# Second LayerNorm by ScalarE with its columns in PSUM, routing weights in two fp16 parts, and up matmuls three units ahead of down

## The diff under test

- The second LayerNorm: variance, the Newton steps' intermediate and the mean are written to three small column groups in bank 7 of PSUM in place of SBUF; the order of factors in the Newton steps differs. VectorE makes `offset = -mean * root`, and ScalarE normalises (four Identity activations with scale and bias) where VectorE did.
- The rows of half 0 are turned at step 13 (was 14). TensorE issues three filler matmuls before it waits for them. The logits of half 0 go to bank 3, and wait for the high part alone. ScalarE loads the Sigmoid table right after it has normalised.
- ScalarE copies the low part of the turned probabilities in all steps (was from step 3 on); the weights' high parts are made at steps 8 to 11, and GpSimd makes the low parts of all units after its last attention step.
- Routing weights are two fp16 parts and a zero part in place of three bf16 parts, scaled by 16384, which the next factor takes back; the tile still has 96 rows.
- `LAG = 2`: `up(n + 3)` is issued ahead of `down(n)`; the product of gate and up waits in four h1 buffers, and the multiplication by the routing weights comes two units later on VectorE. Filler matmuls ahead of the turning of the routing weights: 1 call (was 5).

```diff
-        WHIGH, WLOW = {11: 0, 12: 1, 14: 2, 15: 3}, {14: 0, 15: 1}
-        LOW_ACT = 3
-        WAIT_FOR_W3 = 5
+        WHIGH = {8: 0, 9: 1, 10: 2, 11: 3}
+        LOW_ACT = 0
+        LAST_SHIFT = NT - 4
+        WAIT_FOR_ROWS = 3
+        WAIT_FOR_W2 = 1
         WPEAKS = 6
 ...
-        POST = {0: dict(proj=11, turn=14, logits=14.75, scored=15),
-                1: dict(proj=2, turn=7, logits=9, scored=9, w3=15)}
 ...
-        PER_OP_FIRST, PER_OP, PER_OP_END, PER_OP1 = 2, 5, 2, 3
+        POST = {0: dict(proj=11.5, normalise=13, turn=13, logits=14, scored=14),
+                1: dict(proj=2, normalise=6, turn=7, logits=9, scored=9, w2=15)}
 ...
+        PER_OP1, PER_OP_START = 3, 7
 ...
                     .then_inc(low_ready, 1)
-                if t in WLOW:
-                    pool.wait_ge(low_ready, t + 1)
-                    weights_low(WLOW[t])
-            for u in range(len(WLOW), UNITS):
+            for u in range(UNITS):
                 weights_low(u)
 ...
                 step = POST[hf]
+                if at == step["normalise"]:
+                    act.wait_ge(root_ready, hf + 1)
+                    for r in range(RL):
+                        i = nc.scalar.activation(xn2[:, hf, r], x1[:, hf, r], ACT.Identity, bias=offset[:, r:r + 1],
+                                                 scale=lny[:, r:r + 1])
+                    i.then_inc(xn2_ready, 1)
+                    if hf == 0:
+                        nc.scalar.activation(warm[:, 0:1], bias12[:, 0:1], ACT.Sigmoid)
                 if at == step["turn"]:
 ...
                     if hf:
-                        act.wait_ge(w3_ready, hf)
 ...
-                    logits = ps[:, MISC, 0:RL * NE].rearrange("p (r e) -> p r e", e=NE)
+                        act.wait_ge(w2_ready, hf)
 ...
+                    logits = ps[:, MISC if hf else 3, 0:RL * NE].rearrange("p (r e) -> p r e", e=NE)
                     nc.scalar.activation(gs[:, :, :], logits, ACT.Sigmoid).then_inc(gscore_ready, 1)
-                if at == step.get("w3", NT):
-                    act.wait_ge(w3T_psum, hf + 1)
-                    nc.scalar.copy(W3T[:, hf], ps[0:3 * NE, MISC, 0:TOK // 2].bitcast(BF16)).then_inc(w3T_ready, 1)
+                if at == step.get("w2", NT):
+                    act.wait_ge(w2T_psum, hf + 1)
+                    nc.scalar.copy(W2T[:, hf], ps[0:3 * NE, MISC, 0:TOK // 2].bitcast(F16)).then_inc(w2T_ready, 1)
 ...
                     evacuate_low(t, act, nc.scalar.copy)
-                if t == NT - 3:
-                    nc.scalar.activation(warm[:, 0:1], bias12[:, 0:1], ACT.Silu)
                 if t in WHIGH:
 ...
                 yield from after(i)
-                var, guess, y, t = lnv[:, 0:n], lni[:, 0:n], lny[:, 0:n], lnt[:, 0:n]
+                y = lny[:, 0:n]
+                var, t = small or (lnv[:, 0:n], lnt[:, 0:n])
+                guess = t.bitcast(I32)
+                if mean is not None:
+                    nc.vector.tensor_copy(mean, mv[:, 0:n, 0])
                 yield from after(nc.vector.tensor_scalar(var, mv[:, 0:n, 1], EPS, None, ALU.add))
 ...
                 for _ in range(3):
-                    yield from after(nc.vector.tensor_tensor(t, y, y, ALU.mult))
-                    yield from after(nc.vector.scalar_tensor_tensor(out=t, in0=t, scalar=-0.5, in1=var, op0=ALU.mult, op1=ALU.mult))
+                    yield from after(nc.vector.tensor_tensor(t, var, y, ALU.mult))
+                    yield from after(nc.vector.scalar_tensor_tensor(out=t, in0=t, scalar=-0.5, in1=y, op0=ALU.mult, op1=ALU.mult))
                     yield from after(nc.vector.scalar_tensor_tensor(out=y, in0=t, scalar=1.5, in1=y, op0=ALU.add, op1=ALU.mult))
 ...
                 yield from after(nc.vector.tensor_reduce(wsum[:, :], wgt[:, :, :], axis=AX.X, op=ALU.add))
-                yield from after(nc.vector.tensor_scalar(wsum[:, :], wsum[:, :], 1e-20, 1.0 / ROUTED_SCALING, ALU.add, ALU.mult))
+                yield from after(nc.vector.tensor_scalar(wsum[:, :], wsum[:, :], 1e-20, 1.0 / (ROUTED_SCALING * RSCALE), ALU.add, ALU.mult))
                 yield from after(nc.vector.reciprocal(wsum[:, :], wsum[:, :]))
                 if hf:
-                    v.wait_ge(w3T_psum, hf)
+                    v.wait_ge(w2T_psum, hf)
                 factor = wsum[:, :].unsqueeze(2).broadcast_to([P, RL, NE])
-                nc.vector.tensor_tensor(w3[:, :, 0], wgt[:, :, :], factor, ALU.mult)
+                nc.vector.tensor_tensor(w2[:, :, 0], wgt[:, :, :], factor, ALU.mult)
                 yield from after(nc.vector.tensor_tensor(wgt[:, :, :], wgt[:, :, :], factor, ALU.mult))
-                yield from after(nc.vector.tensor_tensor(wres[:, :, :], wgt[:, :, :], w3[:, :, 0], ALU.subtract))
-                yield from after(nc.vector.tensor_copy(w3[:, :, 1], wres[:, :, :]))
-                nc.vector.tensor_tensor(w3[:, :, 2], wres[:, :, :], w3[:, :, 1], ALU.subtract).then_inc(w3_ready, 1)
+                nc.vector.tensor_tensor(w2[:, :, 1], wgt[:, :, :], w2[:, :, 0], ALU.subtract).then_inc(w2_ready, 1)
 ...
                                                          x_sb[:, hf].rearrange("p l d -> p (l d)"), ps[:, MISC, :], ALU.add))
-                yield from row_stats([x1[:, hf, r] for r in range(RL)])
-                for r in range(RL):
-                    i = normalise_row(xn2[:, hf, r], x1[:, hf, r], r)
-                    if r < RL - 1:
-                        yield
-                i.then_inc(xn2_ready, 1)
+                *small, mean = [ps[:, MISC, 8 * k:8 * k + RL] for k in range(3)]
+                yield from row_stats([x1[:, hf, r] for r in range(RL)], small, mean)
+                nc.vector.scalar_tensor_tensor(out=offset[:, :], in0=mean, scalar=-1.0, in1=lny[:, 0:RL],
+                                               op0=ALU.mult, op1=ALU.mult).then_inc(root_ready, 1)
                 yield
-                v.wait_ge(xn2_ready, hf + 1)
                 yield from from_step(hf, "turn")
 ...
             for t in range(NT):
-                n = 0 if t <= POST[0]["proj"] else PER_OP_FIRST if t == POST[0]["proj"] + 1 else PER_OP
+                if t == LAST_SHIFT:
+                    all_of(divide(t - 2))
+                    now[0] = t
+                    some_of(stage, 1)
+                    beside(shift(t + 3), stage, 2)
+                    beside(divide(t - 1), stage, 1)
+                    some_of(stage, 4)
+                    continue
+                if t > LAST_SHIFT:
+                    beside(divide(t - 1), stage, 1)
+                    now[0] = t
+                    some_of(stage, 9)
+                    continue
                 if t >= 2:
-                    beside(divide(t - 2), stage, n)
-                if t + 3 < NT:
-                    beside(shift(t + 3), stage, n)
+                    all_of(divide(t - 2))
+                all_of(shift(t + 3))
                 filled(t)
 ...
                     weight_factors()
-                now[0] = t - 0.25
                 if t < LOW_ACT:
                     evacuate_low(t, v, nc.vector.tensor_copy)
-                now[0] = t
-                some_of(stage, n)
-            beside(divide(NT - 2), stage, PER_OP_END)
-            beside(divide(NT - 1), stage, PER_OP_END)
+            beside(divide(NT - 1), stage, 1)
             now[0] = NT
-            for hf in range(HALVES):
-                for u in range(UNITS):
-                    m = hf * UNITS + u
-                    n = PER_OP1 if hf == 0 and u > POST[1]["proj"] else 0
-                    if m == 1:
-                        all_of(stage)
-                        stage, now[0] = post(1), 0
-                    v.wait_ge(silu_ready, m + 1)
-                    v.wait_ge(u_psum, m + 1)
-                    if m >= 2:
-                        v.wait_ge(down_done, m - 1)
-                    up_dst = h1 if u else hw
-                    i = nc.vector.scalar_tensor_tensor(out=up_dst[:, m % 2], in0=ps[:, 2 + m % 2, :], scalar=winv[:, 1:2],
-                                                       in1=sg[:, m % 2], op0=ALU.mult, op1=ALU.mult)
-                    if u:
-                        part = after(i)
-                        next(part)
-                        some_of(stage, min(n, 1))
-                        next(part, None)
-                        v.wait_ge(wb_psum, hf * PAIRS + u)
-                        i = nc.vector.tensor_tensor(hw[:, m % 2], h1[:, m % 2], ps[:, 4 + m % 2, :], ALU.mult)
-                    i.then_inc(h_ready, 1)
-                    now[0] = u
-                    some_of(stage, n)
-                if hf == 0:
-                    now[0] = NT
-                    all_of(stage)
 ...
+            def product(m):
 ...
+                u = m % UNITS
+                v.wait_ge(silu_ready, m + 1)
+                v.wait_ge(u_psum, m + 1)
+                old = m - LAG - 2
+                if old >= 0 and old % UNITS == 0:
+                    v.wait_ge(down_done, old + 1)
```

(128 more changed lines are left out.)

## The computation

```python
# attention: 16 heads of 8 columns, causal mask
q, k, v = layernorm(x) @ wq.T, ctx @ wk.T, ctx @ wv.T
x = x + softmax(mask(q @ k.T / sqrt(8))) @ v @ wproj.T
# feed-forward: shared expert (128 wide) and 32 experts (64 wide)
h = layernorm(x)
scores = sigmoid(h @ gate_w.T)
# choice by scores + bias: best 2 of 4 groups, then best 8 experts
w = 2.5 * scores[top8] / (scores[top8].sum() + 1e-20)
routed = sum(w[e] * (silu(h @ eg[e].T) * (h @ eu[e].T)) @ ed[e].T)
x = x + routed + (silu(h @ sg.T) * (h @ su.T)) @ sd.T
```

## Where the time went without the edit

| | |
|---|---|
| median of 3 runs | 186.4 us (185.32 to 188.07) |
| the profiled execution's own time, and its span | 186.98 us, 185.2 us |
| TensorE busy | 156.6 us (85%) |
| VectorE busy | 135.9 us (73%) |
| ScalarE busy | 92.0 us (50%) |
| GpSimd busy | 64.5 us (35%) |
| chain that ended last, by engine | PE 47%, DVE 32%, issue 7%, DMA 6%, ACT 5% |
| ScalarE's table load ahead of the gate scores of half 0 | 1.28 us, from 84.86 us |

### One profiled run, no edit

One profiled execution on the slowest core, in us unless ns is written; L12 is line 12 of the kernel. 1 busy time (PEld: TensorE's weight loads), 2 busy tenths in 40 slices (PEclk: granted clock), 3 DMA queues, 4 the chain that ended last, 5 costly groups with the idle time before them and its releaser, 6 DMA issues.

```text
span 185.2 us, 4389 instructions
## 1 busy us (share of the span) xinstructions
PE 156.6 (85%) x1716; PEld 115.2 (62%) x1716; DVE 135.9 (73%) x360; ACT 92.0 (50%) x159; POOL 64.5 (35%) x86
## 2 busy tenths in 40 slices
PE   0399877899888875299798999999999999999981
PEld 0276755688777765286285866574666666666661
DVE  0639989999999969934984899759995555556661
ACT  2464656876766884559404455495124222222220
POOL 8200066667586886722322355445000000000000
PEclk9999999999999999555589999999999999999997
DMA  6960140032320120000120000000001000000002
GB/s 161 332 274 4 38 107 0 5 92 60 117 71 4 57 62 0 2 4 0 57 57 4 0 0 2 5 0 0 0 0 28 32 0 0 4 0 0 2 0 57
DMA packets 5380, 7.57 MB, mean 41 GB/s; under 512 B 2960, under 2 KB 3216, under 8 KB 5104
## 3 DMA queue, kind: packets, MB, share of 16 engines
q1 hardware_dynamic: 4672, 6.22, 11.1%
q10 hardware_dynamic: 688, 1.07, 2.2%
HBM read 5.61 MB, written 1.05 MB: 36 GB/s over the span
## 4 chain that ended last, share of the span: by engine, by line
PE 47%; DVE 32%; issue 7%; DMA 6%; ACT 5%; ACTq 1%; DVEq 0%
PE ps L1133 15%; PE ps L1110 6%; PE ps L1109 6%; PE ps L1111 6%; DVE mx L607 5%; DVE Sm L608 3%; PE ps L1122 3%; PE ps L925 3%; DMA wat<-wattn 3%; DMA CT<-od 2%; DVE VF L786 2%; DVE QF L786 2%; PE ps L995 2%; DVE KF L786 2%; PE ps L931 1%
## 5 line engine op out<-in xcount | busy, mean ns | idle before, releaser
L543 ACT ACTIVATE sg<-ps,winv 128x512 f32<-128x512 f32 x34 | 23.4, 687 | 47.0 <-PE ps L1111 46.9
L1133 PEld LDWEIGHTS ps<-eds,hw 128*128 128x128 f32 x272 | 35.9, 195 | 8.6 <-DVE hw L896 2.9
L1133 PE MATMUL ps<-eds,hw 128*128 128x128 f32 x272 | 37.2, 280 | 1.5 <-DVE hw L896 1.0
L888 DVE SCALAR_TENSOR_TENSOR h<-ps,winv,sg 128x512 f32<-128x512 f32 x32 | 24.0, 749 | 17.4 <-ACT sg L543 17.1
L1110 PE MATMUL ps<-xl,wh 128*128 128x512 f16 x68 | 26.8, 394 | 0.0
L1111 PE MATMUL ps<-xh,wl 128*128 128x512 f16 x68 | 26.8, 394 | 0.0
L1109 PE MATMUL ps<-xh,wh 128*128 128x512 f16 x68 | 26.7, 393 | 0.0
L896 DVE TENSOR_TENSOR hw<-h,ps 128x512 f32<-128x512 f32 x32 | 21.9, 684 | 2.5 <-PE ps L1122 1.8
L412 POOL TENSOR_TENSOR Pl<-P,Ph 128x616 f16<-128x616 f32 x16 | 21.7, 1356 | 1.3
L397 POOL TENSOR_TENSOR egu<-egu,wfac 128x256 f32<-128x256 f32 x17 | 10.5, 615 | 30.3 <-ACT wh L435 30.0
L429 ACT ACTIVATE P<-Sm,bias,escale 128x616 f32<-128x616 f32 x16 | 14.4, 900 | 3.9 <-DVE Sm L608 3.6
(11 more groups left out here) (139 smaller groups left out, 267.9 us busy)
## 6 DMA issues: line engine op xcount, KB each, us to landing
egu<-eg SPq DMA_DIRECT2D x1, 1088.0 KB, 7.4
egu<-eu SPq DMA_DIRECT2D x1, 1088.0 KB, 9.4
eds<-ed SPq DMA_DIRECT2D x3, 256.0 KB, 2.6
x_sb<-x SPq DMA_DIRECT2D x4, 128.0 KB, 5.2
od<-On SPq DMA_DIRECT2D x2, 256.0 KB, 2.0
CT<-od SPq DMA_DIRECT2D x2, 256.0 KB
KZ<-KF SPq DMA_DIRECT2D x6, 77.0 KB, 2.2
sel<-csel SPq DMA_DIRECT2D x1, 384.0 KB, 5.2
```

Of the source, the lines that this page charges most:

```text
L543: nc.scalar.activation(sg[:, n % 2], ps[:, n % 2, :], ACT.Silu, scale=winv[:, 0:1]).then_inc(silu_ready, 1)
L888: i = nc.vector.scalar_tensor_tensor(out=up_dst[:, m % 2], in0=ps[:, 2 + m % 2, :], scalar=winv[:, 1:2], in1=sg[:, m % 2], op0=ALU.mult, o ...
L1133: last = mm(ps[:, 6, P * r:P * (r + 1)], hw[:, n % 2, P * r:P * (r + 1)], eds[:, at], start=(at == 0 and r == 0), stop=(at == UNITS - 1 an ...
```

## On the chip

The edit saved 2.6% of the run time.

The changed kernel takes 180.7 us, the median of 4 runs (180.36 to 181.29), against 185.86 us for the kernel before beside it. The ratio is 0.974 (95% interval 0.970 to 0.978). The profiled execution took 180.36 us, with a span of 178.6 us against 185.2 us.

A forecast was written before the change was run, and what follows sets the result against it. The prediction took TensorE to bound the 34 feed-forward units, and a VectorE, ScalarE and TensorE chain to be the movable passage before them. Terms of 4, 2.6, 1.5 and 1.2 us took 9.3 off 186.4, giving 177.0 us (173.0 to 181.5).

The forecast's parts named there:

- Collisions with GpSimd: Passage from attention to feed-forward: four-column VectorE steps slowed beside GpSimd's subtraction run free with one operand in PSUM, about 2 us.
- 4 us for the earlier weights: Passage from attention to feed-forward: routing weights reach TensorE at 92 to 95 us in place of 97.37 us, counted as 4 us.
- The sum: Whole kernel: 4 us for earlier weights, 2.6, 1.5 and 1.2 us make 9.3 us off 186.4 us.
- Two ups done ahead: TensorE before the routing weights arrive: two more ups already done in place of filler matmuls, 2 x 1.3 = 2.6 us.
- Fewer stalls, 1.5 us: Feed-forward units: the deeper queue takes ScalarE's table loads of the second half off the path, about 1.5 us of stalls.
- The end: End of the kernel: the last down no longer starts only 2.2 us after its up, about 1.2 us.
- The other side: Last attention steps and first units: the wait for rows keeps the clock at 0.50, four slow units eat the gain, 187 us.

## Afterwards

### Why the prediction was right in direction and range, and its sum too large

**The main cause.** The prediction was 177.0 us, between 173.0 and 181.5, and the kernel took 180.7 us. Two parts of the change carry its net gain of 5.2 us: the LayerNorm's small columns in PSUM, and the queue of three units. With the columns back in SBUF the changed kernel took 184.3 us, with the queue back at one unit 183.5 us, and with both back 187.2 us, a ratio of 1.007 to the kernel before. By the ratios the columns are worth 2.7 us and the queue 2.8 us. What held the gain down is the order of VectorE's work in the passage from attention to feed-forward, which cost 4.1 us, as told below.

**Collisions with GpSimd: right.** The prediction took the slow four-column steps of VectorE (1.20 us in place of 0.16 us) for collisions with GpSimd and put 2 us on them. In the kernel before, the four slow steps of that LayerNorm took 2.2 us more than such steps take alone. In the changed kernel all of them take 0.15 to 0.17 us; with the columns back in SBUF one took 1.21 us again and ended with GpSimd's subtraction, and the last step of the LayerNorm started 2.7 us later. The Trainium skill, "SBUF — State Buffer", section "Who interferes with whom", states that a VectorE instruction with two SBUF inputs contends with a GpSimd instruction that reads SBUF, and one with at most one such input, outside the two-port modes, does not. By that rule, the traces agree on both sides. The price depends on what runs behind the steps: in the kernel before, the columns alone gave only 0.9 us by the ratio (1.6 us by the medians).

**The step that failed: "4 us for the earlier weights".** The prediction added 2 us of collisions and 2 to 2.5 us for the rows a step sooner, the logits without the low part and a table load off the path, and expected the routing weights on TensorE at 92 to 95 us in place of 97.37 us, the later figure if the clock stayed at half. The row of 97.37 us is ScalarE's copy of the turned weights; it now starts at 94.85 us, inside that range but 2.5 us sooner and not 4. The reason was another than the one given: VectorE had the weights 7.8 us sooner (88.3 us against 96.1 us), far more than predicted; yet their first use on TensorE moved only 2.5 us, from 98.0 to 95.5 us. VectorE's new order ran the whole routing chain ahead of the last division and the first products. TensorE needed the first product to get on with its third up: it idled 3.4 us, its clock fell to half for about 3 us, and the turning of the weights stood behind that up, a down, another up and a filler, until 94.4 us. With the products put ahead of the last eight routing steps and nothing else changed, the weights were ready 1.0 us later, yet their first use came at 91.4 us, 6.6 us ahead of the kernel before, and the kernel took 176.55 us. So this order alone cost 4.1 us. The rest of the change (ScalarE's normalisation, the earlier turning, logits without the low part, the early table load, two fp16 parts, and this order) gained nothing as a whole: with columns and queue both put back the ratio was 1.007. The trace of that run shows the same wait: VectorE still had the weights 4.1 us sooner than in the kernel before, but TensorE, whose first down stood ahead of its second up there, waited 4.8 us for the first product and first used the weights 1.0 us later. What these parts would give with the products early but without columns and queue wasn't measured, nor was each of them alone.

**The sum.** Of the 9.3 us forecast the two traces show 6.6 us (spans of 185.2 and 178.6 us). The missing 2.7 us are 1.5 us in the passage (2.5 in place of 4) and the 1.2 us at the end, below. The medians differ by only 5.2 us: the profiled execution of the kernel before, at 186.98 us, was 1.1 us above its median, and that of the changed kernel, at 180.36 us, 0.3 us below.

**Two ups done ahead: right.** 2.6 us were predicted; from the first use of the weights to the last add the kernel needed 4.05 us less, of which two ups are 2.6 us. With the queue at one unit this stretch took 82.8 us again, against 79.3 us.

**Fewer stalls, 1.5 us: the size came out, its cause did not.** The prediction put them on ScalarE's table loads of the second half. In the kernel before, these loads ran from 121.61 to 124.48 us, and TensorE was busy for 5.00 of the 5.00 us from 120 to 125 us. It had stood idle 0.44 us ahead of turning the second half's rows and 0.43 us ahead of a down at 129.84 us, both times behind VectorE. Measured from one selection of routing weights to the next, the unit with the first of these waits took 3.50 us in the kernel before and 2.88 us after; it took 2.94 us also with columns and queue both put back, so this 0.6 us belongs to the rest of the change, most likely to ScalarE's normalisation, since the wait had been for VectorE's. The unit with the second took 3.10 us and then 2.41 us, and 3.10 us in both runs with the queue at one unit, so this 0.7 us is the queue's. Two others shrank by 0.2 us each, and the end grew by 0.2 us. That the sum is 1.5 us is luck.

**The end: wrong.** The prediction expected the wait ahead of the last down to go, for 1.2 us. The gap stayed. Before, 2.96 us passed from the end of the last up (178.39 us) to the end of the last down (181.35 us), for 2.0 us of work (a selection and two downs); after, 5.40 us (169.37 to 174.77 us), for 4.2 us of work (three selections and four downs). About 1.0 us idle became 1.2 us: the selection of the last unit is still issued just ahead of the down before it, so the multiplication by the routing weights and the last down form the same chain.

**The other side.** The prediction named a clock at half through the first units as the way to a slower kernel. The wait for the rows was filled with matmuls; the clock was low for part of it (0.72 on average from 70 to 75 us) and at 1.00 from 76 to 88 us. Without these fillers it was at 0.50 from about 74 to 88 us, and the weights came 2.0 us later, but their first use only 0.5 us, since TensorE then waited less for the product. The median was 1.5 us higher, with overlapping intervals, so their worth isn't settled.

### What to carry to other kernels

A chain's result that comes earlier is worth only what its consumer's queue lets through: before counting the gain, write down what stands ahead of the consumer in its own engine's order, and which other product of the same producer that work waits for. Where a serial chain and a product that keeps TensorE fed share VectorE, put the product into the chain as soon as it can be made; here that was worth 4.1 us, nearly as much as the whole change. When a collision with GpSimd is cleared, look at what VectorE does next in the same window: in the kernel before, the columns alone gave 0.5%; the small steps ended 1.7 us sooner, but the SBUF-to-SBUF normalisation behind them then took 2.52 us in place of 1.36 us. And where undoing some parts of a change brings the old time back, look in the trace at what the remaining parts do before calling them worthless.

### What the runs showed of the hardware

- A VectorE step on 128 x 4 elements can take 1.21 us in place of 0.16 us beside a GpSimd subtraction of 1.35 us, when both its inputs lie in SBUF. With one in PSUM it took 0.15 to 0.17 us beside the same subtraction. A tensor_scalar SBUF to SBUF was held up as well: four of 128 x 128 took 2.52 us when they began inside the subtraction and 1.36 us when they began behind it. The same section of the Trainium skill ("SBUF — State Buffer") names tensor_scalar among the operations that can enter a two-port mode, and says that such a mode contends with GpSimd; these two figures agree.
- At the end of 3.4 us of idle time TensorE's granted clock fell to 0.50, the level of 1.2 GHz, for about 3 us: one up matmul took 0.43 us in place of 0.22 us, and the eight of a down 1.91 us in place of 1.05 us. With the idle stretch cut to 0.65 us the clock stayed at 1.00, and behind one of 2.17 us in the run without fillers too. The idle stretch just before doesn't tell all: six filler matmuls behind the same 1.11 us of idle time took 3.26 us in the changed kernel (clock 0.56 from 73 to 76 us) and 1.80 us in the run with the products early (1.00). Why isn't shown.
- ScalarE's four normalisations of 128 x 128 took 1.65 us in the changed kernel, no less than VectorE's 1.36 us. But all eight of both halves took 0.48 to 0.49 us each, those of half 0 while GpSimd was at work, where VectorE's took 0.33 to 0.83 us each with the columns alone in PSUM.
